# The next group's first graph convolution between the LSTM passes, and normalisation two groups ahead on ScalarE

### What does this kernel compute?

```python
h = jnp.maximum(_layernorm(x, axis=-1), 0.0)
x = x + _L3_gnn_ref(h, adj, Wg0, bg0, Wg1, bg1, Wih, Whh, bih, bhh)

def _L3_gnn_ref(x, adj, Wg0, bg0, Wg1, bg1, Wih, Whh, bih, bhh):
    h = relu(einsum('ts,bsh->bth', adj, x @ Wg0 + bg0))
    h = relu(einsum('ts,bsh->bth', adj, h @ Wg1 + bg1))
    for p in range(1, 5):
        nw = Tv // p
        wins = h[:, :nw * p, :].reshape(Bv * nw, p, Hd)
        last = _lstm_last(Wih[p - 1], Whh[p - 1], bih[p - 1], bhh[p - 1], wins)
        idx = arange(nw) * p + (p - 1)
        h = h.at[:, idx, :].set(last.reshape(Bv, nw, Hd))
    return h
```

### What does the change do?

It does five things in the fourth layer. (1) conv_input is made batch by batch, into the stream's forget bank, ahead of passes 2 and 4 of stream 0 and passes 4 and 7 of stream 1 (FILL); ScalarE and VectorE drain it after the same pass. (2) by_rows of the next group comes before out_rows_of, and VectorE's bias add and ReLU residue of it (head) before the add of the output. (3) Normalisation moves from VectorE to ScalarE and to two groups ahead, half after pass 5 and half after pass 6, with the split after pass 8; the second group's is made by ScalarE in the first group's head. The split rows get tiles of their own. (4) The ReLU before the LSTM writes contiguously and reads with a stride of two. (5) The loops over groups are unrolled.

```diff
-    NORMALISE_AT, SPLIT_AT = 2, 4
+    NORMALISE_AT, SPLIT_AT = (5, 6), 8
+    FILL = {(0, 2): 0, (0, 4): 1, (1, 4): 0, (1, 7): 1}
...
-                self.f = self.agg.view("p b (k d) -> p b k d", k=KT)
+                self.f = sb_split(ctx, n + "f", [P, PAIR, KT, D])
...
-            return part[:, :, b, 0:N // 2].rearrange("p t w -> p w t")
+            return part[:, :, b, 0:N // 2]
...
-            return s.banks[(f + 2) % 4]
+            return s.banks[{AGG_0: FORGET, AGG_0 + 1: FORGET, ROWS: 2, ROWS + 1: 3, AGG_1: 2, AGG_1 + 1: 3, FEATURES: 0, FEATURES + 1: 1}[f]]
...
             def _(act):
...
+                def normalise(s, u, part):
+                    act.wait_ge(s.x_done, PAIR * (u - 2) + 1 if u > 1 else 1)
+                    act.wait_ge(s.ln.has_shift, u + 1)
+                    half = len(s.ln.tiles) // 2
+                    for t in range(part * half, (part + 1) * half):
+                        k, b = s.ln.tiles[t]
+                        last = act.activation(s.ln.rows[:, k, b, :], s.ln.tile(X, STREAMS * u + s.number, k, b), ACT.Identity,
+                                              bias=s.ln.of_tile(s.ln.shift, u, t), scale=s.ln.of_tile(s.ln.rstd, u, t))
+                    if part == 1:
+                        last.then_inc(s.ln.has_rows, 1)
...
-                        act.activation(dst(b), s.full[:, b, :] if n == 0 else s.full[:, b, :].rearrange("p (w t) -> p w t", t=2),
+                        act.activation(dst(b), s.full[:, b, :] if n == 0 else s.full[:, b, :].rearrange("p (w t) -> p t w", t=2),
...
                     agg(s1, u, AGG_1, 1, (0,))
+                    if u == 0:
+                        normalise(s0, 1, 0)
+                        normalise(s0, 1, 1)
                     relu(s0, u, 1, lambda b: spread(s0.h.hi, b))
                     agg(s1, u, AGG_1, 1, (1,))
+                    if u == 0:
+                        normalise(s1, 1, 0)
+                        normalise(s1, 1, 1)
+                        split_input(s0, 1)
                     relu(s1, u, 1, lambda b: spread(s1.h.hi, b))
+                    if u == 0:
+                        split_input(s1, 1)
                     for s, n in ORDER:
                         lstm_step(s, u, n)
...
-                        if ahead and n == SPLIT_AT:
-                            split_input(s, u + 1)
-                    if ahead:
-                        for s in streams:
-                            agg(s, u + 1, AGG_0, 0)
+                        if ahead and (s.number, n) in FILL:
+                            agg(s, u + 1, AGG_0, 0, (FILL[s.number, n],))
+                        if further and n in NORMALISE_AT:
+                            normalise(s, u + 2, NORMALISE_AT.index(n))
+                        if further and n == SPLIT_AT:
+                            split_input(s, u + 2)
...
             def _(pe):
...
+                        if ahead and g == FORGET and (s.number, n - 1) in FILL:
+                            pe.wait_ge(s.drained, 4 * (u + 1) + FILL[s.number, n - 1] + 1)
...
+                def fill(s, u, n):
+
+                    users = [k for k in range(n) if FORGET in gates_of(UNITS[k][1])]
+                    if users:
+                        pe.wait_ge(s.gates_read, READS * u + before[users[-1]] + gates_of(UNITS[users[-1]][1]).index(FORGET) + 1)
+                    conv_input(s, u + 1, FILL[s.number, n])
+
                 def turn(u, ahead):
-                    for s in streams:
-                        by_rows(s, u)
...
                     for s, n in ORDER:
-                        lstm_step(s, u, n)
+                        if ahead and (s.number, n) in FILL:
+                            fill(s, u, n)
+                        lstm_step(s, u, n, ahead)
                     for s in streams:
                         pe.wait_ge(s.gates_read, READS * (u + 1))
                         if ahead:
-                            conv_input(s, u + 1)
+                            by_rows(s, u + 1)
+                    for s in streams:
                         out_rows_of(s, u)
...
-                with pe.Fori(0, GROUPS - 1) as u:
-                    turn(u, True)
-                turn(GROUPS - 1, False)
+                for u in range(GROUPS):
+                    turn(u, u + 1 < GROUPS)
...
             def _(dve):
...
                     for s, n in ORDER:
                         lstm_cell(s, u, n)
                         lstm_h(s, u, n)
-                        if ahead and n == NORMALISE_AT:
-                            s.ln.normalise_dve(dve, X, pair_of(s, u + 1), u + 1)
-                        if ahead and n == SPLIT_AT:
-                            split_input(s, u + 1)
+                        if ahead and (s.number, n) in FILL:
+                            agg(s, u + 1, AGG_0, 0, (FILL[s.number, n],))
+                        if further and n == SPLIT_AT:
+                            split_input(s, u + 2)
                         if n == UN - 1:
                             whole_h(s, u)
                     for s in streams:
                         if ahead:
-                            agg(s, u + 1, AGG_0, 0)
+                            head(s, u + 1)
                         x3(s, u)
```

More of the change, by code:

```diff
@@ L1547, in split_input @@
                     act.wait_ge(s.ln.has_rows, u + 1)
-                    act.activation(s.f.hi, s.rows[:, :, :, :], ACT.Relu).then_inc(s.f_hi, 1)
+                    act.activation(s.f.hi[:, :, :, :], s.rows[:, :, :, :], ACT.Relu).then_inc(s.f_hi, 1)
+                def normalise(s, u, part):
[8 more added lines that the diff above has]
+                        last.then_inc(s.ln.has_rows, 1)
                 def agg(s, u, first, n, batches=range(PAIR)):
@@ L1552, in agg @@
                         act.wait_ge(s.filled, CONV * u + first + b + 1)
-                        act.activation(s.agg.hi[:, b, :], bank_of(s, first + b)[:, :], ACT.Copy).then_inc(s.hi, 1)
+                        bank = bank_of(s, first) if first == AGG_0 else bank_of(s, first + b)
+                        act.activation(s.agg.hi[:, b, :], bank[:, :], ACT.Copy).then_inc(s.hi, 1)
                 def relu(s, u, n, dst):
@@ L1585, in copy_evens, with turn @@
                                    ACT.Copy).then_inc(s.evens, 1)
-                def turn(u, ahead):
+                def turn(u, ahead, further):
                     for s in streams:
@@ L1611, in _, with scales @@
                     split_input(s, 0)
-                for s in streams:
-                    agg(s, 0, AGG_0, 0)
-                with act.Fori(0, GROUPS - 1) as u:
-                    turn(u, True)
-                turn(GROUPS - 1, False)
+                for b in range(PAIR):
+                    for s in streams:
+                        agg(s, 0, AGG_0, 0, (b,))
+                for u in range(GROUPS):
+                    turn(u, u + 1 < GROUPS, u + 2 < GROUPS)
             @block.gpsimd
             def _(pool):
[L1620 to L1629, removed]
+                def scales(s, u):
+                    wait_some(pool, s.ln.has_rows, u)
+                    s.ln.scales(pool, pow_half, u)
+                for u in range(GROUPS):
+                    for s in streams:
+                        scales(s, u)
             @block.tensor
@@ L1633, in convolve, with conv_input @@
                 def convolve(s, first, src, b):
+                    bank = bank_of(s, first) if first == AGG_0 else bank_of(s, first + b)
                     for k in range(KT):
-                        last = split_matmul(pe, bank_of(s, first + b)[:, :], src[:, b, k, :], at[:, k, :], k == 0, k == KT - 1)
+                        last = split_matmul(pe, bank[:, :], src[:, b, k, :], at[:, k, :], k == 0, k == KT - 1)
                     last.then_inc(s.filled, 1)
-                def conv_input(s, u):
+                def conv_input(s, u, b):
                     pe.wait_ge(s.f_lo, u + 1)
-                    for b in range(PAIR):
-                        convolve(s, AGG_0, s.f, b)
+                    convolve(s, AGG_0, s.f, b)
                 def by_rows(s, u):
-                    pe.wait_ge(s.x_done, PAIR * u + 1)
                     for b in range(PAIR):
@@ L1657, in by_features @@
                 def by_features(s, u):
+                    pe.wait_ge(s.x_done, PAIR * u + 1)
                     for b in range(PAIR):
@@ L1672, in lstm_product, with lstm_step @@
                         split_matmul(pe, out(g), w(g), x, start, True).then_inc(s.gates_full, 1)
-                def lstm_step(s, u, n):
+                def lstm_step(s, u, n, ahead):
                     unit = UNITS[n]
@@ L1721, in turn @@
                         if ahead:
-                            conv_input(s, u + 1)
+                            by_rows(s, u + 1)
+                    for s in streams:
                         out_rows_of(s, u)
                 keep_warm(pe, bank_a[0], ident, 40)
+                for b in range(PAIR):
```

(46 more changed lines are left out.)

### What does the profiler show before the change?

How to read it: one execution, slowest core, us unless ns; L and a number is a source line. 1 busy time by engine, 2 the same in 40 slices (tenths; PEclk the granted TensorE clock), 3 DMA queues, 4 the chain that set the end, 5 groups by cost and what they waited for, 6 DMA issues and landing times. The chain is left out here.

```text
span 1194.1 us, 17138 instructions
## 1 busy us (share of the span) xinstructions
PE 1058.9 (89%) x5373; PEld 877.5 (73%) x5373; DVE 882.9 (74%) x2181; ACT 587.7 (49%) x1117; POOL 82.6 (7%) x90
## 2 busy tenths in 40 slices
PE   6899999999999999987897968789988998899886
PEld 5777878787878787875785457669867986798676
DVE  6735676777767675769896576787878787876877
ACT  2323444443535353435255852666376637653754
POOL 0002020202020202020000001100000010000000
PEclk9999999999999999998899999989988998899988
DMA  6000000000000000000000030000100010001001
GB/s 185 10 1 1 1 0 0 0 0 0 0 0 0 0 0 1 0 1 1 1 0 0 1 72 1 0 1 1 37 0 0 0 36 0 0 0 36 0 1 36
DMA packets 27552, 12.63 MB, mean 11 GB/s; under 512 B 7152, under 2 KB 26480, under 8 KB 27504
## 3 DMA queue, kind: packets, MB, share of 16 engines
q1 hardware_dynamic: 27504, 12.09, 3.9%
HBM read 7.89 MB, written 4.19 MB: 10 GB/s over the span
## 5 line engine op out<-in xcount | busy, mean ns | idle before, releaser
L868 DVE TENSOR_TENSOR Y<-bank_a,Y 128x512 f32<-128x512 f32 x48 | 33.1, 690 | 87.9 <-PE bank_a L44 87.9
L1579 ACT ACTIVATE Y<-s_c 128x512 f32<-128x512 f32 (+2 forms) x88 | 45.4, 516 | 96.1 <-DVE s_c L1775 59.5
L741 ACT ACTIVATE Y<-Y,neg_max 128x512 f32<-128x512 f32 x64 | 46.1, 721 | 78.7 <-DVE neg_max L909 76.6
L1573 ACT ACTIVATE Y<-bank_a,gate_bias 128x512 f32<-128x512 f32 (+2 forms) x156 | 75.7, 564 | 10.6 <-PE bank_a L1670 10.0
L1573 ACT ACTIVATE Y<-bank_b,gate_bias 128x512 f32<-128x512 f32 (+2 forms) x156 | 75.6, 562 | 6.5 <-PE bank_b L1670 6.1
L165 POOL TENSOR_TENSOR ln_rstd<-ln_var,pow_half 128x8 f32<-128x8 f32 (+1 forms) x24 | 39.4, 1641 | 504.6 <-DVE ln_var L159 504.6
L173 ACT ACTIVATE Y<-X,ln_shift,ln_rstd 128x128 f32 (+1 forms) x128 | 51.0, 481 | 34.9 <-POOL ln_shift L167 34.9
L1793 DVE TENSOR_TENSOR s_h_hi<-Y 128x512 fp32r<-128x512 f32 (+2 forms) x64 | 35.2, 550 | 37.3 <-ACT Y L1579 37.3
L572 PE MATMUL bank_a<-ident,Y 128*128 128x128 f32 x384 | 54.1, 277 | 5.8 <-ACT Y L173 2.5
L572 PE MATMUL bank_b<-ident,Y 128*128 128x128 f32 x320 | 46.4, 282 | 14.4 <-ACT Y L741 7.2
L42 PE MATMUL bank_a<-x_t_hi,R_hi 128*128 128x512 f32 x144 | 57.1, 397 | 0.0
(11 more groups left out here) (397 smaller groups left out, 3298.0 us busy)
## 6 DMA issues: line engine op xcount, KB each, us to landing
X<-in_x_dram SPq DMA_DIRECT2D x16, 256.0 KB, 4.1
out_dram<-X SPq DMA_DIRECT2D x16, 256.0 KB, 2.6
adj_rows<-in_adj_dram SPq DMA_DIRECT2D x1, 1024.0 KB, 5.8
lstm_raw<-in_L_gnn_Whh_dram SPq DMA_DIRECT2D x1, 768.0 KB, 8.0
w_raw<-in_L_gnn_W_dram SPq DMA_DIRECT2D x2, 128.0 KB, 2.1
wg_raw<-in_L_gnn_Wg_dram SPq DMA_DIRECT2D x2, 64.0 KB, 5.0
bg_raw<-in_L_gnn_bg_dram SPq DMA_DIRECT2D x2, 64.0 KB, 3.5
w_raw<-in_L_gnn_w_dram SPq DMA_DIRECT2D x1, 64.0 KB, 5.1
```

The costliest lines, as they stand in the source:

```text
L741: act.activation(probs[:, nt, :], scores[:, nt, :], ACT.Exp, bias=neg_max[:, b, nt:nt + 1], scale=-1.0, accum_out=row_sum[:, b, nt:nt + 1] ...
L868: dve.tensor_tensor(g_full[:, b, :], banks_0[f % A_BANKS][:, :], g_bias[:, j, :], ALU.add).then_inc(a_drained, 1)
L1573: act.activation(dst, src, ACT.Tanh if g == CELL else ACT.Sigmoid, bias=gate_bias[:, p - 1, g:g + 1]).then_inc(s.gates_read, 1)
L1579: act.activation(dst, src, ACT.Tanh).then_inc(s.has_tc, 1)
```

### How long did it take before?

| what | value |
|---|---|
| median of 3 runs (lowest to highest) | 1196.37 us (1194.55 to 1200.26) |
| the profiled execution, its own time | 1196.1 us |
| its span | 1194.1 us |
| mean granted TensorE clock | 0.954 |
| busy share of the span: PE, DVE, ACT, POOL | 89%, 74%, 49%, 7% |
| fourth layer's groups | about 717 to 846, 846 to 963, 963 to 1080, 1080 to 1194 us |
| group 846 to 963: PE, DVE, ACT busy | 103.9, 94.7, 67.0 us of 117; granted clock 0.93 |
| add of the output to X (L1816), two | 1.28 us |
| bias add (L1752), two; ReLU residue (L1758), one | 1.29 us; 0.69 us |
| residue of the first convolution (L1746), one | 0.69 us |
| contiguous ReLU on ScalarE (L1558), one | 0.64 us |
| normalisation on ScalarE in other layers (L173), 128 tiles | 51.0 us busy, 0.40 us a tile |

### What was predicted before the run?

No single engine limits the passes; TensorE sets the boundary, VectorE after the change. 8.5 us times three is 25 us, with 3 us for layout, against 4 us in the first group: net 24 us, 1172 us, 8 in 10 between 1155 and 1189.

### What happened to the run time?

The kernel now needs 1.7% less time.

The changed kernel takes 1177.12 us (median of 4 runs, 1176.74 to 1179.08) against 1197.88 us of the kernel before on the same chip (1194.55 to 1200.26): a ratio of 0.9832, 95% interval 0.9803 to 0.9861. The profiled execution took 1179.08 us, its span is 1177.3 us.

What follows compares the result with a forecast made beforehand.

Steps and rivals of the forecast that it cites:

- main mechanism: The next group's four convolutions, about 2.75 us each, move from the group boundary into the passes where TensorE idles.
- The boundary term: At each of three group boundaries VectorE then sets the pace and reaches the next statistics 5 us earlier.
- The normalisation term: On VectorE's chain: 4.1 us less for two streams, less 2 us for four residues that come in among the passes.
- The clock term: In the one- and two-step LSTM passes, where TensorE's clock falls to 0.54: a steadier clock gives 1.5 us a group.
- The layout term: Second ReLU on ScalarE: its 1.16 us may fall towards 0.64, or not; 3 us taken in all.
- The first group's 4 us: In the first group's head ScalarE normalises the second group's rows, about 3.2 us a stream: a cost of 4 us.
- The danger named as the strongest: ScalarE waits for each inserted convolution and normalises between gates; every group loses 11 + 6.4 us: about 1207 us.

### Why was the prediction right, and which of its steps were off?

The forecast of 1172 us in a range of 1155 to 1189 us holds the measured 1177.1 us, and the direction and the main mechanism are right. That the sum came so close is in part luck: the terms for the normalisation (2.1 us a group) and the clock (1.5 us a group) brought little or nothing that can be seen and the first group cost more than its 4 us, while the layout brought more than its 3 us and the unrolled loops, which had no term, about 6 us.

**The main cause.** The four first convolutions of the next group, 11 us of TensorE, stood behind the last LSTM pass and held up the next head; between the passes TensorE had idle time for them (passes 0 to 3 of the second group: 27.0 us busy of 36.0 before, 30.7 of 34.1 after). Put back at the boundary with everything else of the change kept, the kernel took 1189.8 us instead of 1177.1, and each of three boundaries with the head behind it grew by 6.0 us. The passes gave part of that back, so with the rest of the change in place the move is worth 12.7 of the 20.8 us, or 4.2 us a boundary. Only one of the four convolutions goes into the one- and two-step passes that the prediction looked at; two stand ahead of pass 4 and one ahead of pass 7. The two ahead of pass 4 cost nothing that can be seen: the third group's passes 4 to 6 take 22.0 us with them, as before.

**The boundary term** was 5 us for each of three, on the reading that VectorE's own work would then set the boundary and reach the next statistics 8.8 us after the last whole-h pass. In the trace after VectorE does follow there without a gap, in 7.4 us, against 14.0 us before: 6.6 us. But not all of the 14.0 us was TensorE's, as the prediction had read it. With the loops unrolled and nothing else changed the same stretch takes 12.0 us. So about 2 of the 6.6 us belong to the unrolling and 4.6 us to the convolutions and the order; the step holds, a little too large.

**The normalisation term** said that VectorE loses 4.1 us of normalisation, gets 2 us of residues back, and that the move to ScalarE is free outside the first head. Passes 0 to 3 of the first three groups did shrink by 1.9 us each. But the work came back where the prediction charged nothing: in the first two groups passes 4 to 6 grew by 2.8 us and passes 7 to 10 by 2.0 and 2.9 us, 10.5 us in all. ScalarE works between the gates of passes that alternate between two streams, and these rows show it in passes 5 and 6 of the kernel after (L1592 is the tanh of the cell, L1557 the normalisation, L1586 the gates):

```profile
924.53 0.49 ACT L1592 ACTIVATE Y<-s_c 128x344 f32<-128x344 f32 x1 [0.70 <-DVE s_c L1810]
924.92 1.64 ACT L1557 ACTIVATE Y<-X,s_ln_shift,s_ln_rstd 128x128 f32<-128x128 f32 x4
926.47 1.83 ACT L1586 ACTIVATE Y<-bank_a,gate_bias 128x344 f32<-128x344 f32 x4
928.99 0.49 ACT L1592 ACTIVATE Y<-s_c 128x344 f32<-128x344 f32 x1 [0.70 <-DVE s_c L1810]
929.39 1.63 ACT L1557 ACTIVATE Y<-X,s_ln_shift,s_ln_rstd 128x128 f32<-128x128 f32 x4
```

Four tiles (1.64 us together), the gates of the other stream and a tanh make a full period of 4.46 us with 0.70 us of waiting. With the normalisation on VectorE after pass 2 instead, passes 4 to 6 fell to 22.0 us and passes 0 to 3 rose from 34.1 to 36.8 us, and the kernel took 1179.8 us, no measurable difference: giving the normalisation to ScalarE bought nothing. What the part as a whole is there for is another thing: the rows of the next group have to be split before pass 2, so that the convolutions can stand among the passes. The rest of the 10.5 us, 2 to 3 us in passes 7 to 10, stayed in that run. It comes from the split, which now follows pass 8. These rows of VectorE in the kernel after (L1804 opens a turn of one stream, L1774 is the split) show it:

```profile
944.19 1.22 DVE L1774 SCALAR_TENSOR_TENSOR s_f_lo<-Y,s_f_hi 128x1024 fp32r<-128x1024 f32 x1
945.32 0.42 DVE L1804 TENSOR_TENSOR Y<-Y 128x258 f32<-128x258 f32 x1
948.31 1.22 DVE L1774 SCALAR_TENSOR_TENSOR s_f_lo<-Y,s_f_hi 128x1024 fp32r<-128x1024 f32 x1
949.44 0.42 DVE L1804 TENSOR_TENSOR Y<-Y 128x258 f32<-128x258 f32 x1
952.42 0.42 DVE L1804 TENSOR_TENSOR Y<-Y 128x258 f32<-128x258 f32 x1
```

A turn that ends with the split takes 4.12 us (945.32 to 949.44), the next, without it, 2.98 us: 1.14 us for each of two streams. The third group, which has a convolution in these passes but no split, takes 25.0 us there, 2.2 us less than the first two. With the convolutions back at the boundary and the split left in its place, the first two groups still take 27.7 and 27.0 us. No run moved the split alone.

**The clock term** was 1.5 us a group. The granted clock in passes 0 to 3 did rise from 0.86 to 1.00 in the second group, but nothing shows that this was worth anything there: in the changed kernel with the normalisation put back on VectorE these passes took 36.8 us at a clock of 1.00, with one convolution and its residue of 0.69 us added, and in the kernel before 36.0 us at 0.86. In passes 7 to 10 the kernel before took 25.2 us in the two groups with a clock of 0.95 and 0.94 and 24.3 us in the one with 1.00, so the steadier clock may have given 0.9 us in two groups there; no run tries it. Where the clock matters is the boundary, which the prediction did not see. With the same convolutions between the passes but the output's transposes and adds ahead of the next head, TensorE waits 4.07 and 2.94 us, the clock falls to 0.50, and the kernel takes 1209.3 us, slower than the kernel before. With 28 useless matmuls in these waits at each boundary the clock stays at 1.00 and the kernel takes 1185.6 us, 9.9 us less than the kernel before on the same chip. Of the 10.3 us that a boundary with its head costs more in the other order, 7.4 are the clock and 2.9 the order itself. So the new order is what makes the move pay: it gives TensorE the products by rows between the last pass and the waits. The clock does dip in the changed kernel (0.66 in 855 to 860 us, 1.00 again from 860 us on), but behind the products by rows. The whole change without the new order loses 11 us, with it it wins 21. The Trainium skill's page "TensorE: Matmul & The Clock Gate" says, under "What's actually happening", that activity releases a throttled state of 1.2 GHz and idleness brings it back; the two clocks of these runs, 0.50 and 1.00, agree. That TensorE is busy again was not enough to bring the clock back at once here: it stayed at 0.50 through some 10 us of the products by rows.

**The order seems to have no worth of its own while the convolutions stand at the boundary.** The kernel with them back there, in the new order, took 29.1 us for a boundary and its head, the kernel before 32.3 us. The layout alone gives 1.3 us of the difference and the unrolled loops alone 1.8 us, which leaves 0.1 us. That is worked out from single effects, which need not add up; no run has the new order alone.

**The layout term** was 3 us in all and left open. The ReLU ahead of the LSTM, which now writes contiguously, takes 0.66 to 0.69 us on ScalarE instead of 1.11 to 1.24. Alone in the kernel before the new layout brings a ratio of 0.9943 (0.9924 to 0.9962), 4.6 to 9.1 us: the term was too small.

**Unrolling was named in the change and has no term in the sum.** Alone it brings a ratio of 0.9954 (0.9937 to 0.9970), 3.6 to 7.5 us. In the loop ScalarE loads a table twice in each of three groups, 1.28 us each time; unrolled it loads one in all, and the heads of the second and third group are 0.9 us shorter. Two of the three boundaries are 1.7 and 1.6 us shorter, where the loop's edge left about 1.5 us between VectorE's last add and its next bias add.

**The first group's 4 us** were right in size for its head, 4.3 us; another 2.3 us came ahead of it, most of it behind the first normalisation, where the statistics of the second group now stand in VectorE's order. So the first group cost 6.6 us. The danger named as the strongest, ScalarE held up by each inserted convolution, did not come: the third group has one convolution in passes 4 to 6 for each stream and takes 22.0 us there, as before.

### What carries over to other kernels?

Work for an engine that idles in one stage and sets the time in another is worth moving, but look at what the emptied stage leaves that engine to wait for: put the work that is ready first, ahead of what waits, or the clock falls and the next stage pays. Work moved from one engine to another in a chain that alternates between the two is not removed: price the place where it lands, not only the place it leaves. When a change unrolls a loop, price that too: look for table loads and the gap at the loop's edge in each turn, and for how much of them lies on the chain.

### What did the runs show of the hardware that was not expected?

- TensorE idle for 4.07 and 2.94 us with 1.94 us of transposes between had its clock at 0.50 for more than 10 us of full work behind it (860 to 870 us at 5.00 us busy of 5, up to 868.3 us the products by rows with 128 columns), which cost 7.4 us a boundary. The clock was back (0.89 in 870 to 875 us) after matmuls with 512 columns had started at 868.3 us.
- A write of 512 words that changes between two regions 2 KB apart with every word takes 1.11 to 1.24 us on ScalarE, and a contiguous write with a read of every second word takes 0.66 to 0.69 us, against 0.63 to 0.64 us with both contiguous. On VectorE the same change takes the longest residue from 1.21 to 0.70 us. The Trainium skill's page "SBUF — State Buffer" says, under "Door 1: The DMA port swizzle", that consecutive accesses to the same 16-byte line run at full rate from two hits a line on; a read with a stride of 8 bytes has two, and it runs at nearly full rate here. The write before had one.
- The loop over groups reloads ScalarE's table twice a turn, 1.28 us each, though the unrolled kernel does with one load for all groups. The Trainium skill's page "ScalarE: Activation LUTs" puts a load at about 1283 ns under "What ACT_TABLE_LOAD costs", which the trace has to the nanosecond; the 1380 ns of drain that it adds do not show: from the ReLU's start to the first gate the load cost 1.54 us in all, and 0.9 us of that showed in the length of the head.
